# Routing row numbers made inside the first attention's turns, and 2048 rows of the routed table for each expert

## The chip, the cores and the metric

The program runs on one core of one Trainium2 chip. The metric is the device time of one execution in microseconds (us); the median of the runs is taken. TensorE is called PE, its weight loads PEld, VectorE DVE, ScalarE ACT, GpSimd POOL and SyncE SP.

## The reference

`x` is 2048 tokens of 256 numbers, the context 1601 rows of 256. Four layers are added to `x` in turn: a one-head attention with a layer norm, a mixture of experts, a two-way attention with a gate, and a gated linear layer. The change lies in the second:

```python
logits = xf @ router_w.T + expert_bias          # 2048 x 8
rw, sel = jax.lax.top_k(logits, TOPK)           # the two best experts of 8
rw = jax.nn.softmax(rw)
combine = jnp.einsum('tk,tke->te', rw, one_hot(sel, E))
def body(acc, ew):
    e1, e3, e2, cw = ew
    return acc + cw[:, None] * _ffn(xf, e1, e2, e3), None
out, _ = jax.lax.scan(body, zeros, (w1, w3, w2, combine.T))
out = out + shared                              # two shared experts, all tokens
```

`_ffn(x, w1, w2, w3)` is `silu(x @ w1.T) * (x @ w3.T) @ w2.T` with a hidden width of 512.

## The kernel before

The kernel is written engine by engine; every stage is a `Block`, and all five engines wait for one another at its end (a barrier). Nothing sorts the instructions: each engine runs its own list in the order written, with waits on semaphores. float32 operands are split into a rounded part and a rest (`_hi`, `_lo`), and each product is three matmuls (`mm3`, lines 74 to 78). ACT makes the `_hi`, DVE (or POOL) the `_lo`. Tokens stand in 16 tiles of 128 (`NT`).

The stages, in order:
- The preamble (block at line 2343) loads and splits weights, takes row statistics, and folds two weight pairs into `EW` (ACT, line 2398), kept in on-chip memory until the last stage.
- `ingest` turns the tokens. Two calls of `static_pass` follow (line 871): "f0" makes Q and a token product, "kv0" makes K and V. `static_pass` has a parameter `on_sync`, a function run by SP inside the block, which no call uses here.
- `first_attention` (line 915) runs `turns_all` = 21 turns. In turn i, PE makes the scores of tile i, transposes and weights those of tiles i-1 and i-2, joins the context of tile i-3 (`join`, which waits for `cx_split`), turns tile i-5 (`turn_tokens`, which waits for DVE's `added`) and makes its router logits (`logits`). Turns 16 to 20 have no scores left; they drain the pipeline. POOL's list in a turn is `split(i-3)` (lines 1108, 1110, gives `cx_split`), `add(i-4)`, then `inverse` for tile i-3 and for tile i-4 (its last instruction is line 1101). DVE takes the maxima, makes the `_lo` of the weights (`low`, line 1140), and runs `join`, `token_low` and others between them. SP loads the shared expert's weights and then clears the routed table in HBM, 6144 rows by 12 DMAs of 512 KB (`clear_table`, line 2523).
- `moe_phase` (line 1220) first has a block of its own for the routing, for all 16 tiles at once: DVE finds the two best experts, two matmuls count the tokens ahead (lines 1269, 1270), and a chain of small DVE instructions gives each token its two row numbers `pos` and each 256-row tile its expert (`table`). An expert's rows begin where those of the expert ahead of it end, rounded up to 256, so no row number is known before all 2048 tokens are counted. Then `shared_expert` runs on PE, ACT and DVE, while POOL scatters the tokens into the table, 32 indirect DMAs (line 1337).
- `routed_experts` (line 572) runs 23 tiles of 256 rows, each with the weights of its expert read from HBM; SP reads `table` (line 614) and issues the loads. `closing_expert` gathers the results, and `cross_phase` is the second half of the kernel.

Places that the text speaks of:

```python
for i in range(turns_all):                      # POOL, before
    if real(i - 3): split(i - 3)
    if real(i - 4): add(i - 4)
    if real(i - 3): inverse(i - 3, MV, RSTD, SHIFT, stat1, inv1)
    if real(i - 4): inverse(i - 4, MV2, R2, H2, stat2, inv2)
```

Of the kernel before, what the change touches and what calls it, by code (L numbers as in the profile page):

```python
# [13 lines left out]
I32 = mybir.dt.int32  # L14
# [20 lines left out]
NR = (2 * S + E * (RT - 1)) // RT  # L35

# [44 lines left out]
def build(nc, A, out):  # L81
    top = ExitStack()
    with top:
# [23 lines left out]
        EW = sb(top, "EW", [P, 2, DC * D])  # L107
# [63 lines left out]

        def request_shared(ctx, tag, e, raw):
# [7 lines left out]
        def shared_expert(tag, raw, loads, XT_hi, XT_lo, on_pool=None, after=None):  # L180

            NB, FC, TB = S // 512, F // P, 4
            W = DC * F * 2 + FC * D
            with ExitStack() as ctx:
# [4 lines left out]
                (whi, wlo, hd, sd, gd, ghi, glo, yd, yf) = sems(  # L189
                    ctx, " ".join(tag + s for s in "whi wlo hd sd gd ghi glo yd yf".split()))  # L190
# [13 lines left out]
                if on_pool:  # L204
                    blk.gpsimd(on_pool)

                @blk.scalar
                def _(act):
                    for k in range(3):
                        act.wait_ge(loads[k], 16)  # L210
                        act.activation(piece(w_hi, k), piece(raw, k), ACT.Copy).then_inc(whi, 1)

# [17 lines left out]
                def _(dve):  # L230
                    for k in range(3):
                        dve.wait_ge(whi, k + 1)
                        dve.tensor_tensor(piece(w_lo, k), piece(raw, k), piece(w_hi, k).bitcast(F32),
                                          ALU.subtract).then_inc(wlo, 1)

# [13 lines left out]
                    def block(b, first):  # L249
                        for c in range(FC):  # L250
# [7 lines left out]
                            if c == 1 and not first:  # L258
                                add(b - 1)
                    block(0, True)  # L260
# [4 lines left out]
                    if after:  # L265
                        after(dve, yf, NB + 1)

                @blk.tensor
                def _(pe):
# [14 lines left out]
                    def result(b, c):  # L284
# [3 lines left out]
                        for t in range(TB):  # L288
                            m = mm3(pe, wide[:, 512 * t:512 * t + D], g_hi[:, c, t * P:(t + 1) * P],
# [5 lines left out]
                    def block(b, first):  # L295
                        for c in range(FC):
                            hidden(b, c)
                            if first and c == 2:
# [273 lines left out]
        def routed_experts(table, rows_in, rows_out):  # L572
# [6 lines left out]
            with ExitStack() as ctx:  # L579
# [30 lines left out]
                def _(sp):  # L610
                    start_loads(sp)

                    def load(j, par, first):
                        e = sp.value_load(table[0:1, ds(j, 1)] if not first else table[0:1, j:j + 1], min_val=0, max_val=E - 1)
                        sp.wait_ge(td, j + 1)
                        sp.dma_start(xr[:, par, :, :], rows_in[ds(j * RT, RT), :].rearrange("(t p) d -> p t d", p=P))\
# [298 lines left out]
        def first_attention(Q_hi, Q_lo, scale, K_hi, K_lo, V_hi, V_lo, wof, router, Fx, XT_hi, XT_lo, LG, on_sync):  # L915
# [7 lines left out]
            with ExitStack() as ctx:  # L923
# [22 lines left out]
                turns_all = nq + 5  # L946
                blk = ctx.enter_context(nc.Block())
                blk.sync(on_sync)
# [14 lines left out]
                def _(pe):  # L963
                    def scores(i, g):
                        x = slice(i * P, (i + 1) * P)
                        keys = slice(512 * g, 512 * g + widths[g])
                        mm3(pe, wide[:, keys], Q_hi[:, 0, x], Q_lo[:, 0, x], K_hi[:, 0, keys], K_lo[:, 0, keys],
# [45 lines left out]

                    for i in range(turns_all):
                        if real(i):
                            if i:
                                pe.wait_ge(exp_done, i)
                            for g in range(G):
                                scores(i, g)
                        elif i == nq:  # L1020
                            pe.wait_ge(exp_done, nq)
# [69 lines left out]
                def _(pool):  # L1091
# [31 lines left out]
                    for i in range(turns_all):  # L1123
# [6 lines left out]
                        if real(i - 4):  # L1130
                            inverse(i - 4, MV2, R2, H2, stat2, inv2)

                @blk.vector
                def _(dve):
# [54 lines left out]

                    for i in range(turns_all):  # L1190
                        if real(i):
# [3 lines left out]
                        if real(i - 1):  # L1195
                            low(i - 1, 0)
                        if real(i - 3):
                            join(i - 3)
                        if real(i - 1):
                            low(i - 1, 1)  # L1200
                        if real(i - 3):
                            partial(i - 3, Fx, added, stat1)
                        if real(i - 5):
                            token_low(i - 5)
                        if real(i - 3):
                            aggregate(i - 3, MV, stat1)
                        if real(i - 1):
                            low(i - 1, 2)
                        if real(i - 4):
                            partial(i - 4, X, residual, stat2)  # L1210
                        if real(i - 2):
                            finish(i - 2)
                        if real(i - 4):
                            aggregate(i - 4, MV2, stat2)
                        if real(i - 1):
                            low(i - 1, 3)
                        if real(i - 5):
                            keep_logits(i - 5)

        def moe_phase(ph, w12, pos, table, XT_hi, XT_lo, XN, LG, raw, loaded):  # L1220


            rows_out = nc.dram_tensor("routed_results", (NR * RT, D), F32, kind="Internal").ap()
            with ExitStack() as ctx:
                rank = sb(ctx, "rank", [P, NT, E])
                ranki = sb(ctx, "ranki", [P, NT, E], I32)
                t3, LG2, oh1, oh2, before, slot = (sb(ctx, n, [P, NT, E]) for n in
                                                   ("t3", "LG2", "oh1", "oh2", "before", "slot"))
                chosen = sb(ctx, "chosen", [P, NT, E], F32R)
                m1, m2, tm, dd, ex = (sb(ctx, n, [P, NT]) for n in ("m1", "m2", "tm", "dd", "ex"))  # L1230
                count_e, tiles_e, first_e, end_e = (sb(ctx, n, [P, E]) for n in ("cnt", "tls", "fst", "end"))
                lim = sb(ctx, "lim", [P, E, E])
                limi = sb(ctx, "limi", [P, E, E], I32)
# [1336 lines left out]
```

## Time and profile before

| | us |
|---|---|
| median of 3 runs | 1175.74 (1174.08 to 1176.74) |
| profiled execution, its own time | 1173.96 |
| its span in the trace | 1172.3 |
| PE busy | 1046.8 (89% of the span) |
| DVE busy | 712.2 (61%) |
| ACT busy | 510.7 (44%) |
| POOL busy | 352.5 (30%) |

The span is what the trace covers; the execution's own time is 1.7 us longer. Busy counts computing instructions, and the issue of DMAs is not in it. The share is a mean over stages with different limits: what a change in one stage is worth is read in that stage.

### The profile page before, as it was taken

The numbers are of one execution on the slowest core, as the hardware profiler recorded it, in microseconds if no ns is written. First come the engines' busy times: TensorE is split into PE (matmuls) and PEld (weight loads), VectorE is DVE, ScalarE is ACT, GpSimd is POOL, SyncE is SP. The second block draws the span as 40 slices with busy tenths as digits, with TensorE's granted clock in tenths as the row PEclk, the third lists the DMA queues.
The fourth block names the chain that finished last, engine by engine and source line by source line (L and its number), as shares of the span: only waits on it lengthen the run. The fifth ranks groups of instructions, "written<-read, shape, count | busy, mean of one in ns | idle before, by whom it ended". The sixth has DMA issues, their size and how long they took to land. (4 is left out here: it accounts for less than half of the span.)

```text
span 1172.3 us, 20171 instructions
## 1 busy us (share of the span) xinstructions
PE 1046.8 (89%) x7272; PEld 964.4 (82%) x7272; DVE 712.2 (61%) x1679; ACT 510.7 (44%) x1039; POOL 352.5 (30%) x576
## 2 busy tenths in 40 slices
PE   2889999529959999999699999999999999999994
PEld 2779999518849999999587889889898999999983
DVE  4547777353338888888467545545545666666652
ACT  3435666312236666666244543333343443433331
POOL 2032454527100000000561200000014757666530
PEclk9899999759979999999799999999999999999985
DMA  6043000002057667775420420000000111111000
GB/s 204 1 133 137 1 2 1 1 19 99 28 190 236 228 220 231 245 233 172 127 80 4 141 46 1 1 1 1 1 1 15 22 25 23 28 28 29 10 10 10
DMA packets 67498, 87.47 MB, mean 75 GB/s; under 512 B 5664, under 2 KB 48288, under 8 KB 67424
## 3 DMA queue, kind: packets, MB, share of 16 engines
q1 hardware_dynamic: 49056, 61.57, 16.4%
q0 software_dynamic: 15536, 22.81, 6.7%
q10 hardware_dynamic: 2832, 2.10, 0.6%
q8 instruction: 46, 0.75, 0.3%
q14 instruction: 28, 0.23, 0.1%
HBM read 63.66 MB, written 22.81 MB: 74 GB/s over the span
## 5 line engine op out<-in xcount | busy, mean ns | idle before, releaser
L1792 ACT ACTIVATE XT_lo<-bank 128x512 fp32r<-128x512 f32 x116 | 64.0, 554 | 168.3 <-PE bank L1550 168.3
L76 PE MATMUL bank<-V_hi,XT_lo 128*128 128x256 f32 x416 | 123.8, 298 | 1.0 <-DVE XT_lo L2074 1.0
L78 PE MATMUL bank<-V_hi,XT_lo 128*128 128x256 f32 x416 | 117.2, 282 | 0.0
L77 PE MATMUL bank<-V_lo,XT_lo 128*128 128x256 f32 x416 | 117.2, 282 | 0.0
L2074 DVE TENSOR_TENSOR XT_lo<-bank,XT_lo 128x512 fp32r<-128x512 f32 x116 | 73.2, 632 | 66.8 <-ACT XT_lo L1792 66.5
L76 PE MATMUL bank<-rx_hi,rw_hi 128*128 128x256 f32 x368 | 106.9, 291 | 4.2 <-DVE rw_lo L687 4.2
L77 PE MATMUL bank<-rx_lo,rw_hi 128*128 128x256 f32 x368 | 104.7, 285 | 0.0
L78 PE MATMUL bank<-rx_hi,rw_lo 128*128 128x256 f32 x368 | 104.7, 284 | 0.0
L2079 DVE TENSOR_REDUCE part<-wide 128x1 f32<-128x512 f32 x116 | 72.6, 626 | 48.7 <-PE wide L78 45.6
L76 PE MATMUL wide<-K_hi,XT_hi 128*128 128x512 f32 x232 | 93.0, 401 | 3.4 <-issue 2.4
L687 DVE TENSOR_TENSOR rw_lo<-rraw,rw_hi 128x1024 fp32r<-128x1024 f32 x72 | 87.9, 1222 | 11.0 <-ACT rw_hi L647 11.0
L637 POOL DMA_DIRECT2D routed_results<-rys x23 | 16.6, 720 | 242.5 <-DVE rys L710 242.5
L78 PE MATMUL wide<-K_hi,XT_hi 128*128 128x512 f32 x232 | 88.2, 380 | 0.0
L77 PE MATMUL wide<-K_lo,XT_hi 128*128 128x512 f32 x232 | 88.2, 380 | 0.0
L76 PEld LDWEIGHTS bank<-V_hi,XT_lo 128*128 128x128 f32 x416 | 78.6, 189 | 4.2 <-DVE XT_lo L2074 2.5
L1798 ACT ACTIVATE Fx<-wide,nmax 128x1024 f32<-128x1024 f32 (+1 forms) x58 | 58.6, 1010 | 53.1 <-DVE nmax L2086 53.1
L77 PEld LDWEIGHTS bank<-V_lo,XT_lo 128*128 128x128 f32 x416 | 79.2, 190 | 0.4
L78 PEld LDWEIGHTS bank<-V_hi,XT_lo 128*128 128x128 f32 x416 | 78.4, 188 | 0.0
L647 ACT ACTIVATE rw_hi<-rraw 128x1024 fp32r<-128x1024 f32 x72 | 75.6, 1050 | 0.5 <-DMA rraw<-w2T 0.5
L76 PEld LDWEIGHTS bank<-rx_hi,rw_hi 128*128 128x128 f32 x368 | 71.2, 193 | 4.6 <-issue 4.6
L77 PEld LDWEIGHTS bank<-rx_lo,rw_hi 128*128 128x128 f32 x368 | 71.3, 194 | 0.0
L78 PEld LDWEIGHTS bank<-rx_hi,rw_lo 128*128 128x128 f32 x368 | 71.2, 193 | 0.0
(433 smaller groups left out, 3299.3 us busy)
## 6 DMA issues: line engine op xcount, KB each, us to landing
rraw<-w1T SPq DMA_DIRECT2D x24, 512.0 KB, 5.3
rraw<-w3T SPq DMA_DIRECT2D x24, 512.0 KB, 5.1
rraw<-w2T SPq DMA_DIRECT2D x24, 512.0 KB, 3.9
routed_rows<-zeros SPq DMA_DIRECT2D x12, 512.0 KB, 7.9
rxr<-routed_rows SPq DMA_DIRECT2D x24, 256.0 KB, 4.2
routed_results<-rys POOLq DMA_DIRECT2D x23, 256.0 KB, 4.4
XT_hi<-queries POOLq DMA_DIRECT2D x16, 256.0 KB, 3.2
X<-x ACTq DMA_DIRECT2D x4, 512.0 KB, 14.3
```

Source lines behind the costliest of these rows:

```text
L76: pe.matmul(out, wh, xh, start=first, stop=False)
L77: pe.matmul(out, wh, xl, start=False, stop=False)
L78: return pe.matmul(out, wl, xh, start=False, stop=last)
L637: pool.dma_start(rows_out[ds(j * RT, RT), :].rearrange("(t p) d -> p t d", p=P), ys[:, par, :].rearrange("p (t d) -> p t d", d=D)).then_in ...
L647: act.activation(w_hi[:, par, k * DC * F:(k + 1) * DC * F], raw[:, k * DC * F:(k + 1) * DC * F], ACT.Copy).then_inc(whi, 1)
L687: dve.tensor_tensor(w_lo[:, par, k * DC * F:(k + 1) * DC * F], raw[:, k * DC * F:(k + 1) * DC * F], w_hi[:, par, k * DC * F:(k + 1) * DC * ...
L1792: act.activation(weights(g, nk, 0), transposed(g, nk), ACT.Copy).then_inc(sem["high"], 1)
L1798: m = act.activation(prob(i % 2, a, b), wide[:, a:b], ACT.Exp, bias=nmax[:, 0:1], scale=scale, accum_out=rsum[:, half, i:i + 1])
L2074: dve.tensor_tensor(weights(g, nk, 1), transposed(g, nk), weights(g, nk, 0).bitcast(F32), ALU.subtract).then_inc(sem["low"], 1)
L2079: dve.reduce_max(part[:, g:g + 1], wide[:, 512 * g:512 * g + min(512, n - 512 * g)], AX).then_inc(sem["chain"], 1)
```

## The change

Each expert now owns 2048 rows of the table, so that an expert's first row is known from the start and a token's row number needs only the tokens ahead of it. The table grows from 6144 to 16640 rows (8 x 2048 and 256 rows of zeros for unused tiles). Four parts follow.

1. Row numbers are made for four tiles at a time. A class `Routing` cuts the chain into 20 small DVE instructions (`link`, k = 0 to 19) and a count on PE of 8 matmuls (`count`, between links 11 and 12). For tiles 0 to 11 they stand in the attention: 6 links in turns 9, 10, 13, 14, 17, 18 and 8 links in turns 11, 15, 19, with the count at the head of the latter. For tiles 12 to 15 they stand in `shared_expert`, with the table of tiles (`tabulate`) and the mixing weights (`weights`). The routing block is gone.
2. The scatters of tiles 0 to 7 (16 of 32) stand at the end of POOL's turns 12 to 19, two in each.
3. The table is cleared earlier, by SP inside the block of "f0", with 33 DMAs (32 of 512 KB and one of 256 KB). POOL waits for them ahead of the first scatter, in turn 12.
4. `EW` no longer stays on chip: ACT stores it to HBM at the end of the preamble and waits for that, and SP loads it back in `cross_phase`. SP reads a second table (`row_table`) for each tile of the routed experts.

```diff
+ROWS = E * S + RT
...
+            def count(self, pe, b, bank):
+                pe.wait_ge(self.step, STEPS * b + 12)
+                m = self.chosen[:, :, :].rearrange("p i e -> p (i e)")
+                pe.matmul(bank[:, 0:4 * E], self.below[:, :], m, start=True, stop=False)
+                for i in range(1, 4):
+                    pe.matmul(bank[:, i * E:4 * E], self.ones[:, :], m[:, 0:(4 - i) * E], start=False, stop=False)
+                for i in range(4):
+                    r = pe.matmul(bank[:, 4 * E:5 * E], self.ones[:, :], m[:, i * E:(i + 1) * E], start=False, stop=i == 3)
+                r.then_inc(self.ranked, 1)
...
+            def scatter(self, pool, i, k, pos, rows, rows_in):
+                pool.wait_ge(self.step, STEPS * (i // 4) + (17 if k == 0 else 20))
+                pool.indirect_dma_start(rows_in[:, :], bass.IndirectOffsetOnAxis(ap=pos[:, k, i:i + 1], axis=0),
+                                        rows[:, i * D:(i + 1) * D], None).then_inc(scattered, 16)
...
+                @blk.gpsimd
+                def _(pool):
...
+                    for i in range(8, NT):
+                        for k in range(2):
+                            R.scatter(pool, i, k, pos, XN, rows_in)
...
+                    split(0)
+                    split(1)
+                    route(0, 7)
...
+                            if first and c == 1:
+                                R.count(pe, 3, ranks)
...
+                        at = slice(j, j + 1) if first else ds(j, 1)
+                        e = sp.value_load(table[0:1, at], min_val=0, max_val=E - 1)
+                        r = sp.value_load(row_table[0:1, at], min_val=0, max_val=ROWS - RT)
...
                     for i in range(turns_all):
+                        if i and i <= nq:
+                            pe.wait_ge(exp_done, i)
+                        if i >= 11 and (i - 11) % 4 == 0:
+                            R.count(pe, (i - 11) // 4, ranks)
...
                             inverse(i - 4, MV2, R2, H2, stat2, inv2)
+                        if real(i - 12) and i - 12 < 8:
+                            if i == 12:
+                                pool.wait_ge(R.cleared, all_cleared)
+                            for k in range(2):
+                                R.scatter(pool, i - 12, k, pos, Fx, rows_in)
...
                         if real(i - 1):
                             low(i - 1, 0)
+                        route(i, 0)
                         if real(i - 3):
                             join(i - 3)
                         if real(i - 1):
                             low(i - 1, 1)
+                        route(i, 1)
...
+                    act.wait_ge(fold_kept, 2)
+                    act.dma_start(folded_dram, EW[:, :, :].rearrange("p e n -> p (e n)")).then_inc(fold_stored, 16)
+                    act.wait_ge(fold_stored, 16)
...
+            def clear_rows(sp, de):
+
+                for r in range(0, ROWS, P * FR):
+                    n = min(P * FR, ROWS - r) // P
+                    sp.dma_start(rows_in[r:r + P * n, :].rearrange("(p r) d -> p r d", p=P),
+                                 zeros[:, :].unsqueeze(1).to_broadcast([P, n, D])).then_inc(cleared, 16)
+            static_pass("f0", NT, XT_hi, XT_lo, fc_products, None, fc_out, (q_products, q_hi, q_lo), on_sync=clear_rows)
...
-                sp.wait_ge(cleared, 16 * n)
```

How SP's list stands before, from the end of the preamble to the end of the first attention (the branches are block entries; `L948` enters the attention's block):

```order
L2343 UNCONDITIONAL_BRANCH
L948 UNCONDITIONAL_BRANCH
L131 DMA sraw<-w1T 128x2x512
L131 DMA sraw<-w3T 128x2x512
L131 DMA sraw<-w2T 128x4x256
L2523 DMA routed_rows<-zeros 512x1x256 x12
L923 UNCONDITIONAL_BRANCH
```

And with the change, where `L137` enters the block of "f0", `L1088` leaves it, and `L1166` enters the attention's:

```order
L2482 UNCONDITIONAL_BRANCH
L137 UNCONDITIONAL_BRANCH
L2632 DMA routed_rows<-zeros 512x1x256 x32
L2632 DMA routed_rows<-zeros 256x1x256
L1088 UNCONDITIONAL_BRANCH
L1166 UNCONDITIONAL_BRANCH
L132 DMA sraw<-w1T 128x2x512
L132 DMA sraw<-w3T 128x2x512
L132 DMA sraw<-w2T 128x4x256
L1139 UNCONDITIONAL_BRANCH
```

The clears stand in another block, ahead of the loads, and there are 33 in place of 12.

POOL's list before, from the last `inverse` of one turn of the attention over the `split` and `add` of the next:

```order
L1097 TENSOR_SCALAR R<-MV 128x1
L1099 TENSOR_TENSOR R<-R,mhalf 128x1
L1101 TENSOR_SCALAR H<-MV,R 128x1
L1108 CAST cx_hi<-cx 128x128
L1110 TENSOR_TENSOR cx_lo<-cx,cx_hi 128x128
L1116 TENSOR_TENSOR Fx<-Fx,rows 128x256
```

And with the change, between turns 12 and 13 and likewise up to turn 19:

```order
L1318 TENSOR_SCALAR R<-MV 128x1
L1320 TENSOR_TENSOR R<-R,mhalf 128x1
L1322 TENSOR_SCALAR H<-MV,R 128x1
L258 DMA routed_rows<-Fx,pos 16640x256 x2
L1329 CAST cx_hi<-cx 128x128
L1331 TENSOR_TENSOR cx_lo<-cx,cx_hi 128x128
L1337 TENSOR_TENSOR Fx<-Fx,rows 128x256
```

Two indirect DMAs of POOL stand between the end of one turn and the split that the next turn's join waits for.

## Rows read from the trace of the kernel before

**Rows 1.** Stretches: length; busy PE, PEld, DVE, ACT, POOL; clock; DMA share; GB/s.

```profile
42.00:61.00 19.00, 17.57 (x146) 17.43 (x147) 9.77 (x25) 3.09 (x8) 0.00 (x0) 1.00 0.01 1
...
75.50:92.80 17.30, 12.35 (x62) 10.22 (x63) 9.63 (x23) 5.54 (x12) 9.34 (x4) 0.90 0.99 333
105.00:205.00 100.00, 99.16 (x730) 91.33 (x728) 75.77 (x232) 64.41 (x142) 49.49 (x117) 1.00 0.00 1
...
236.40:259.00 22.60, 0.66 (x2) 0.50 (x2) 14.90 (x63) 4.06 (x6) 3.48 (x7) 0.50 0.02 6
259.00:331.00 72.00, 69.81 (x384) 60.43 (x384) 27.23 (x49) 18.68 (x33) 31.86 (x31) 0.98 0.17 57
```

**Rows 2.** Timeline around the routing block: start us, us, instruction, idle before and its releaser.

```profile
236.24 0.17 DVE L1188 TENSOR_TENSOR LG<-bank,rows 128x8 f32<-128x8 f32 x1 [1.53 <-PE bank L78]
255.45 2.95 ACT L211 ACTIVATE s0w_hi<-sraw 128x1024 fp32r<-128x1024 f32 x3 [10.38 <-PEq L1224]
259.01 0.79 PE L76 MATMUL bank<-XT_hi,s0w_hi 128*128 128x512 f32 x1 [13.18 <-DVE s0w_lo L233]
```

**Rows 3.** Timeline of SP's queue at the head of the attention (the longer row merges twelve).

```profile
75.50 0.38 SPq L131 DMA_DIRECT2D sraw<-w1T  x1
76.95 17.27 SPq L2523 DMA_DIRECT2D routed_rows<-zeros  x12
76.95 1.36 SPq L2523 DMA_DIRECT2D routed_rows<-zeros  x2
89.84 2.91 SPq L2523 DMA_DIRECT2D routed_rows<-zeros  x2
```

**Rows 4.** SP's waits: line, released by, us in total, times, longest.

```profile
SPq L873 <- PEq L873: 32.8, 2, 18.0
SPq L923 <- DMA routed_rows<-zeros: 5.9, 1, 5.9
```

**Rows 5.** POOL's indirect DMAs in the shared expert: the group (ns min/median/max), and one.

```profile
L1337 POOL DMA_INDIRECT routed_rows<-Fx,pos x32: 959/963/1677, 256.6 to 299.1; - x32
260.11 0.96 POOL L1337 DMA_INDIRECT routed_rows<-Fx,pos  x1 [0.30 <-issue]
```

**Rows 6.** Timeline of POOL and PE in one full turn of the attention.

```profile
155.94 0.27 POOL L1101 TENSOR_SCALAR H<-MV,R 128x1 f32<-128x1 f32 x1
156.15 0.29 POOL L1108 CAST cx_hi<-cx 128x128 fp32r<-128x128 f32 x1
156.53 0.46 POOL L1110 TENSOR_TENSOR cx_lo<-cx,cx_hi 128x128 fp32r<-128x128 f32 x1
157.43 0.36 PE L76 MATMUL bank<-W_hi,cx_hi 128*128 128x256 f32 x1
```

**Rows 7.** Timeline of POOL, PE and DVE in turns 16 and 17, without scores.

```profile
207.14 0.27 POOL L1101 TENSOR_SCALAR H<-MV,R 128x1 f32<-128x1 f32 x1
208.24 0.39 PE L76 MATMUL bank<-W_hi,cx_hi 128*128 128x256 f32 x1 [0.58 <-POOL cx_lo L1110]
216.78 0.48 DVE L1169 SCALAR_TENSOR_TENSOR Fx<-bank,RI,Fx 128x256 f32<-128x256 f32 x1 [2.58 <-PE bank L78]
```

**Rows 8.** Timeline of two small matmuls of PE at the full clock.

```profile
153.31 0.25 PE L76 MATMUL bank<-W_hi,XT_hi 128*128 128x8 f32 x1
153.42 0.25 PE L77 MATMUL bank<-W_lo,XT_hi 128*128 128x8 f32 x1
```

**Rows 9.** Preamble's last ACT and POOL work, and a 512 KB store's landing time (DMA issues).

```profile
27.87 0.60 ACT L2398 ACTIVATE EW<-bank 128x512 f32<-128x512 f32 x1 [1.28 <-PE bank L78]
30.47 1.04 POOL L165 TENSOR_TENSOR RSTD<-RSTD,mhalf 128x4 f32<-128x4 f32 x1
queries<-K_hi POOLq DMA_DIRECT2D x2, 512.0 KB, 3.3
```

**Rows 10.** Timeline of SP's queue at the head of the routed experts.

```profile
332.15 0.46 SPq L131 DMA_DIRECT2D sraw<-w2T  x1
333.49 0.37 SPq L616 DMA_DIRECT2D rxr<-routed_rows  x1
```

More of the change, by code:

```diff
@@ L35 @@
 NR = (2 * S + E * (RT - 1)) // RT
+ROWS = E * S + RT
+STEPS = 20
 def pairs(eng, n, body):
@@ L178, in request_shared, with shared_expert @@
             return loaded
-        def shared_expert(tag, raw, loads, XT_hi, XT_lo, on_pool=None, after=None):
+        def shared_expert(raw, loads, XT_hi, XT_lo, R, pos, back_pos, w12, table, row_table, XN, rows_in):
+            tag = "s0"
             NB, FC, TB = S // 512, F // P, 4
@@ L211, in _ @@
                         act.activation(piece(w_hi, k), piece(raw, k), ACT.Copy).then_inc(whi, 1)
+                    act.wait_ge(spread, 1)
+                    act.activation(ex[:, :], dd[:, :], ACT.Exp).then_inc(powered, 1)
                     def hi(n0, c):
@@ L230, in _, with split @@
                 def _(dve):
-                    for k in range(3):
+                    def split(k):
                         dve.wait_ge(whi, k + 1)
@@ L234, in _, with route, weights @@
                                           ALU.subtract).then_inc(wlo, 1)
+                    def route(first, last):
+                        for k in range(first, last):
+                            R.link(dve, 3, k, pos, ranks)
+                    def weights(k):
+                        if k == 0:
+                            r = dve.tensor_scalar(one[:, :], ex[:, :], 1.0, None, ALU.add)
+                        elif k == 1:
+                            r = dve.reciprocal(w12[:, 0, :], one[:, :])
+                        else:
+                            r = dve.tensor_tensor(w12[:, 1, :], ex[:, :], w12[:, 0, :], ALU.mult)
+                        r.then_inc(weighed, 1)
+                        dve.wait_ge(weighed, k + 1)
@@ L259, in block @@
                                 add(b - 1)
+                            if first and c == 0:
+                                route(7, 12)
+                            if first and c == 1:
+                                route(12, 14)
+                                route(14, 17)
+                            if first and c == 2:
+                                route(17, 20)
+                                dve.wait_ge(R.step, STEPS * 4)
+                            if first and c == 3:
+                                for k in range(6):
+                                    tabulate(k)
+                            if b == 1 and c != 1:
+                                for k in {0: range(6, 10), 2: range(10, 15), 3: range(15, 20)}[c]:
+                                    tabulate(k)
+                            if b == 2 and c == 0:
+                                dve.wait_ge(powered, 1)
+                                for k in range(3):
+                                    weights(k)
+                            if b == 2 and c == 2:
+                                for k in range(20, 24):
+                                    tabulate(k)
                     block(0, True)
@@ L297, in block @@
                             hidden(b, c)
+                            if first and c == 1:
+                                R.count(pe, 3, ranks)
                             if first and c == 2:
```

341 lines of the change are left out of this document (200 added, 141 removed).

## The prediction

> **What bounds the kernel now.** I read the stretches of the span first, then the timelines where an engine stands, then the waits. PE bounds: it works 99.16 of the 100 us from 105 to 205 (the attention's full turns) and 69.81 of the 72 us of the shared expert [rows 1]. A large hole lies between them. The last router logits are on chip at 236.24 + 0.17 = 236.41, and PE starts the shared expert at 259.01 [rows 2], after doing 0.66 us of work in 22.6 [rows 1]. In that hole DVE runs the routing chain, 63 instructions in 14.90 us, 0.24 us each [rows 1]. This hole is what the change can win. Two engines that seem free must be watched, since the change gives them work. SP issues the 12 clears at 76.95 and is held 17.27 us by them [rows 3], with the DMA engines 99% busy at 333 GB/s [rows 1]. POOL is busy only half the time in the full turns, but its last instruction of a turn (line 1101) and the split that the next turn's join needs follow one another with no gap, 156.15 to 156.53 + 0.46 = 156.99, and PE begins the join at 157.43 [rows 6]: 0.44 us of slack. Without scores there is none: PE stood 0.58 us for `cx_lo` in turn 16, and DVE stood 2.58 us for PE's join in turn 17 [rows 7].
>
> **The change, part by part.** The sum is made against the profiled execution (its own time 1173.96 us, span 1172.3); the median of the runs, 1175.74, is 1.8 above it.
>
> (a) *The hole.* The routing block goes. The attention ends at a barrier, and ACT can split the expert's weights at once: its loads were issued at 75.50 [rows 3]. At the other barrier of this kind ACT starts at 255.45, about 0.5 us after DVE's last instruction, and PE 3.56 us behind ACT (259.01 - 255.45) [rows 2]. So PE starts at 236.41 + 0.5 + 3.6 = 240.5 in place of 259.0: **-18.5**. The bounds are near: -19 with no barrier cost, and -16 if the barrier costs ACT 3 us in place of 0.5, since this one closes a stage with many more semaphores to clear.
>
> (b) *The clears in "f0".* The block of "f0" lasts as long as SP waits in it today, 18.0 us [rows 4]; SP does nothing there. With the change SP issues 33 clears, 32.5 in 512 KB units, and the barrier at the end of the block waits for SP too, though nobody in the block needs the zeros. What SP pays is the row of the clears: the first two took 1.36 us together, two late ones 2.91 (1.46 each), and 15 transfers of 512 KB (3 loads, 12 clears) took 75.50 to 94.22 = 18.7 us [rows 3]. The further 17.5 at 1.44 us, the slope of the late ones, give 25.2, together 43.9 us. The block lasts 43.9 in place of 18.0: **+25.9**. The lower bound: the last completion came 5.9 us after the last issue [rows 4], so SP leaves with some 4 us of data in flight, and at a slightly better rate this is +21; the upper, all at 1.46 and the block's exit late, +29. PE stands through it, and its clock should fall: in the hole of today the clock is 0.50, which is the 1.2 GHz level, and the shared expert behind it has a mean of 0.98 over 72 us [rows 1], which is 0.02 x 72 = 1.4 us of full-clock work lost. I put the same ahead of "kv0": **+1.4** (0 to 3).
>
> The Trainium skill, "DMA: Bandwidth & Descriptors", section "Anatomy of one DMA — SWDGE (gpsimd) path", speaks against this term: dispatch costs some 50 ns, and many descriptors can be emitted before their cost shows up. By it SP would be out of "f0" long before 18 us and (b) would be 0; the row of 1.46 us for each clear speaks for the other, for this queue once it is full, and the measurement is taken.
>
> (c) *The scatters in the turns.* A scatter takes 0.96 us and an issue gap of 0.30 [rows 5], so two are 2.52 us, ahead of the next turn's split. Turns 12 to 17 issue scatters ahead of a split (turns 13 to 18). Three of those splits are in full turns, where 0.44 us is slack: 2.1 us each, 6.3, since the loop (split, join, statistics, inverse, scatters, split) repeats every turn. The very first pays some 0.5 more: the longest scatter is 1.677 [rows 5]. In the drain there is no slack: 3 x 2.5 = 7.6. The pair of turn 18 delays an `add` that has some slack: 1.5 of 2.5. The pair of turn 19 ends before PE's last logits. Together **+15.9**. The bounds: if only the drain pays, +8; if each scatter takes the 1.68 us of the slowest [rows 5], 14 of them cost 0.7 more each, +26.
>
> That half of the scatters is done early wins nothing by itself: today the last starts at 299.1 [rows 5], and the shared expert runs to 331.
>
> (d) *Links and counts in the turns.* A link costs DVE up to 0.24 us (the mean of the routing chain). DVE works 75.77 of 100 us there [rows 1], so the time fits, but link 0 stands ahead of `join`, on which `turn_tokens` of PE waits. I count one link, 0.2, in each of seven turns, and the rest hidden in DVE's waits for ACT: 1.4. A count is 8 matmuls at 0.11 us [rows 8], 0.9; in turn 11 it is paid, in turns 15 and 19 PE stands for POOL's split anyway. With 0.3 for the wait of link 12 on the count: **+2.6** (1 to 6).
>
> (e) *The shared expert.* One count more, on PE's path: **+0.9**. The 13 links and 24 steps of the table lie in DVE's 45 idle us of 72 [rows 1], 5 or 6 in each piece of 4 us; if that cover were too thin, PE would stand for `gate`, 1 us in each of four or five pieces.
>
> (f) *The stores and loads of* `EW`. ACT ends the second fold at 28.47, a store of 512 KB lands in 3.3 [rows 9], with its issue about 32.3 to 33, against POOL's last instruction at 31.51, which ends the preamble today [rows 9]: **+1.3** (0 to 3). The load back is issued in `cross_phase` a dozen turns ahead of its use: 0.
>
> (g) *SP's second table.* One table is read between the issue that ends at 332.61 and the one at 333.49 [rows 10], 0.9 us; a second adds as much at the head of the routed experts, where PE waits for these loads: **+0.9**. Later tiles are loaded a tile ahead: 0.
>
> Sum: -18.5 + 25.9 + 1.4 + 15.9 + 2.6 + 0.9 + 1.3 + 0.9 = **+30.4**. On 1173.96 this is 1204.4 us.
>
> **The rivals.**
> - *SP's queue takes the clears at the pace of the first two*, 0.68 us each: 33 take 22.4 us, the block grows by 4.4 in place of 25.9, and the clock has less time to fall. The sum is smaller by 21.5 + 1.4: +7.5, 1181.5 us. For: nothing was in flight ahead of these clears. Against: 8 of 12 were slow, and 17 MB at 333 GB/s is 51 us. 8%.
> - *POOL is slower beside a busy DVE.* In the shared expert DVE works 27.23 of 72 us, in the turns 76 of 100 [rows 1]; the slowest scatter took 1.677 us there. If most in the turns are nearer to it than to the median, (c) is +22 to +26 and PE, idle 2 to 3 us in each turn, may get windows at the lower clock: +37 to +42, 1211 to 1216 us. 15%. [...]
> - *The other sign: an instruction that issues a DMA gives its queue back at once.* Then neither SP in "f0" nor POOL between turns holds anybody; (b), its clock and (c) are 0, and the sum is 30.4 - 27.3 - 15.9 = -12.8: 1161 us. The point from which it decides: the terms other than (b) and (c) make -12.8, so the change is faster by more than 0.2% (2.3 us, about what a measurement of this kernel can tell from no change) if (b) and (c) together cost under 10.5. Against: SP's wait for the last clear began at 94.22, after the issues, and POOL's scatters stand 1.26 us apart although nothing else holds them. 5%.
>
> **How the numbers follow.** My case has 72%: +30.4, with (b) -5 to +3, (c) -8 to +4, (d) to +3, which do not all fall together: 1192 to 1211. The range takes in most of the second rival and leaves out the first and third, 13%, and the ends: 1188 to 1215. Faster: the third rival, 0.05. Same: 0.02, between the first and the third. Slower: 0.93.
>
> **What would show it.** SP: the clears from about 42 to 86 us, the last ones 1.4 us apart, and the stretch of "f0" 44 us long with PE idle from 60 on. PE's clock at 0.50 at the start of "kv0". POOL: two indirect DMAs between line 1322 and line 1329 in turns 12 to 17, and PE idle some 2 us ahead of each join from turn 13 on, released by POOL `cx_lo`; full turns of 10.7 in place of 8.5 us. PE idle 4 to 5 us, not 22.6, ahead of the shared expert. If "f0" still lasts 18 us, (b) is wrong; if the turns from 13 on keep their 8.5 us, (c) is.

## The result, and the profile after

The change makes the kernel **slower by 51 us**: 1225.68 us median (1220.74 to 1228.68, 10 runs) against 1174.84 for the kernel before (10 runs), ratio 1.0435, 95% interval 1.0414 to 1.0457. The prediction was 1204.4 us (1188 to 1215): the sign was right, the time lies 11 us above the range. The profiled execution is 1229.18 us, with a span of 1227.5; before it was 1173.96 and 1172.3. So its differences add up to 55.2 us, 4 more than those of the medians.

The stretches answer to [rows 1]. Columns: length; busy PE, PEld, DVE, ACT, POOL; granted clock; DMA share; GB/s. They are f0, kv0, the turns with scores in three pieces, the drain, the hole, and the shared expert.

```profile
43.60:90.50 46.90, 19.88 (x144) 19.69 (x144) 9.64 (x24) 3.08 (x8) 0.00 (x0) 0.68 1.00 334
90.50:117.30 26.80, 25.83 (x120) 25.68 (x120) 6.63 (x20) 6.20 (x20) 0.00 (x0) 0.50 0.16 53
117.30:182.98 65.68, 60.42 (x398) 54.31 (x399) 44.97 (x127) 34.98 (x78) 28.35 (x51) 0.94 0.08 25
182.98:230.40 47.42, 45.13 (x321) 41.42 (x320) 34.64 (x121) 27.58 (x61) 21.07 (x49) 0.96 0.00 1
230.40:272.50 42.10, 31.63 (x192) 29.03 (x190) 21.04 (x79) 17.10 (x38) 21.85 (x39) 0.84 0.07 23
272.50:310.30 37.80, 20.80 (x110) 18.49 (x110) 12.71 (x56) 7.83 (x17) 23.37 (x42) 0.67 0.09 31
310.30:316.00 5.70, 1.09 (x3) 0.91 (x4) 3.50 (x9) 2.95 (x3) 1.82 (x6) 0.50 0.02 4
316.00:391.80 75.80, 69.97 (x391) 60.81 (x389) 35.96 (x96) 19.50 (x34) 14.57 (x15) 0.97 0.11 36
```

Start with the second row, for which the prediction had allowed 0 to 3 us. The same 120 matmuls of kv0 took 14.8 us before. They now take 26.8, at a clock of 0.50 (1.2 GHz) from end to end, with PE busy 96% of the time. PE hardly waits for anything in it: the work itself runs at half speed.

```profile
60.70:75.50 14.80, 13.84 (x120) 13.73 (x120) 6.63 (x20) 6.21 (x20) 0.00 (x0) 1.00 0.01 2
```

That row is kv0 in the same view of the kernel before. The wait ahead of it was predicted. First SP's queue in the timeline, to be read against [rows 3], then PE's wait for the block's end (PEq is PE's sequencer), among the waits between 40 and 120 us:

```profile
43.57 46.27 SPq L2632 DMA_DIRECT2D routed_rows<-zeros  x33
```

```profile
PE bank L78 <- PEq L1088: 27.1, 1, 27.1
```

33 clears hold SP 46.27 us, 1.40 each; the block lasts from 43.62 to 90.55, 46.9 us, against 18.1 before (42.65 to 60.74). PE stands 27.1 us, and that stand is what comes ahead of the slow kv0.

In the attention the spacing of POOL's `cx_lo` tells what each turn costs (8.53 us in a full turn before, 7.87 and 6.27 for the last two splits). Splits 9 to 15 now come 12.92, 11.53, 12.18, 12.30, 14.54, 10.49 and 10.82 us after one another. Two kinds of turn are longer. This is a scatter turn, to be read against [rows 6]:

```profile
229.72 0.27 POOL L1322 TENSOR_SCALAR H<-MV,R 128x1 f32<-128x1 f32 x1
230.59 1.26 POOL L258 DMA_INDIRECT routed_rows<-Fx,pos  x1 [0.60 <-issue]
232.16 0.98 POOL L258 DMA_INDIRECT routed_rows<-Fx,pos  x1 [0.30 <-issue]
233.13 0.31 POOL L1329 CAST cx_hi<-cx 128x128 fp32r<-128x128 f32 x1
233.53 0.46 POOL L1331 TENSOR_TENSOR cx_lo<-cx,cx_hi 128x128 fp32r<-128x128 f32 x1
234.04 0.58 PE L78 MATMUL bank<-W_hi,cx_hi 128*128 128x256 f32 x1 [2.55 <-POOL cx_lo L1331]
```

`cx_hi` started 0.21 us behind `H`; it now starts 3.41 behind, and PE stands 2.55 us for it, in place of the 2.1 that were forecast. The other kind is the count turn, which I had at 1.2 us:

```profile
207.49 0.18 DVE L230 TENSOR_TENSOR chosen<-oh 128x32 fp32r<-128x32 f32 x1
207.82 0.25 PE L249 MATMUL wide<-chosen,below 128*128 128x32 f32 x1 [1.69 <-DVE chosen L230]
207.92 0.47 PE L251 MATMUL wide<-chosen,ones 128*128 128x24 f32 x3
208.25 0.59 PE L253 MATMUL wide<-chosen,ones 128*128 128x8 f32 x4
208.70 0.48 PE L78 MATMUL wide<-K_hi,Q_hi 128*128 128x512 f32 x1
208.95 0.19 DVE L233 TENSOR_TENSOR before<-wide,carry 128x32 f32<-128x32 f32 x1 [1.20 <-PE wide L253]
...
212.75 0.16 DVE L1376 TENSOR_REDUCE a0top<-a0part 128x1 f32<-128x4 f32 x1
```

The count stands ahead of the scores in PE's program and needs the last link of the turn before. DVE issues that link at the very end of its turn, so PE, which is a little ahead of DVE, stands 1.69 us; with the 0.9 of the count every score is 2.6 us later. Behind the stand the clock falls too: from 210.3 to 213 us it is 0.50, and the scores of 512 columns there take 0.63 us in place of 0.40. DVE, in order, has `a0top` 4.26 us after `H` (that starts at 208.49), where it was 1.14 behind the `H` of [rows 6]. The split comes 4.4 us late.

The hole, to be read against [rows 2], and the head of the routed experts, against [rows 10]:

```profile
310.30 0.17 DVE L1414 TENSOR_TENSOR LG<-bank,rows 128x8 f32<-128x8 f32 x1 [1.53 <-PE bank L80]
311.41 2.95 ACT L320 ACTIVATE s0w_hi<-sraw 128x1024 fp32r<-128x1024 f32 x3 [3.10 <-PEq L1139]
314.91 0.80 PE L78 MATMUL bank<-XT_hi,s0w_hi 128*128 128x512 f32 x1 [4.66 <-DVE s0w_lo L344]
```

```profile
389.28 0.46 SPq L132 DMA_DIRECT2D sraw<-w2T  x1
391.79 0.41 SPq L831 DMA_DIRECT2D rxr<-routed_rows  x1
```

From the last logits to PE's first matmul it is 4.4 us in place of 22.6.

**Where the 55.2 us are.** Each value is the difference of one event's time between the two traces. f0's first matmul is 1.0 late; kv0's first 29.8 (f0 +28.8); the loads at the head of the attention 41.8 (kv0 +12.0); the first `cx_lo` 43.5 (first turns +1.7); the last logits 74.1 (turns +30.6); the shared expert's first matmul 55.9 (hole -18.2); its end, by SP's next loads, 57.1 (+1.2); the first matmul behind the routed experts' weight split 57.6 (+0.4); the end 55.2 (-2.4).

The last of these terms needs a landmark of its own: SP's load of the gate weights `WgT` in `cross_phase`, here before, in the change, and in run 7 of the experiments.

```profile
L1482 SPq DMA_DIRECT2D sraw<-L_xattn_WgT x1: 368/368/368, 643.1 to 643.1; - x1
L1608 SPq DMA_DIRECT2D sraw<-L_xattn_WgT x1: 368/368/368, 700.1 to 700.1; - x1
L1611 SPq DMA_DIRECT2D sraw<-L_xattn_WgT x1: 368/368/368, 631.8 to 631.8; - x1
```

From there to the end of the span it is 529.2 us before, 527.4 in the change, and 519.5 to 527.4 in the twelve experiments, none of which edits anything there. So spans can differ by some us for a reason that lies outside the stages changed. Where that matters below, the time of the last router logits is given as well.

### The profile page after: what moved, and what is told of

The parts are those of the page before. It is cut to its first block and busy times, and to the rows that moved or that the text cites. A ratio compares the mean times of both kernels' runs of the same rounds, so it can differ in the third digit from the quotient of the medians.

```text
span 1227.5 us, 20413 instructions
## 1 busy us (share of the span) xinstructions
PE 1075.8 (88%) x7302; PEld 992.3 (81%) x7302; DVE 718.6 (59%) x1735; ACT 511.2 (42%) x1039; POOL 352.7 (29%) x579
## 3 DMA queue, kind: packets, MB, share of 16 engines
q1 hardware_dynamic: 60032, 72.84, 18.5%
## 5 line engine op out<-in xcount | busy, mean ns | idle before, releaser
L902 DVE TENSOR_TENSOR rw_lo<-rraw,rw_hi 128x1024 fp32r<-128x1024 f32 x72 | 87.9, 1222 | 10.9 <-ACT rw_hi L862 10.8
```

Source lines behind the costliest of these rows:

```text
L902: dve.tensor_tensor(w_lo[:, par, k * DC * F:(k + 1) * DC * F], raw[:, k * DC * F:(k + 1) * DC * F], w_hi[:, par, k * DC * F:(k + 1) * DC * ...
```

## The experiments

Two theories stand against each other on each point. By mine (theory A), as the trace after reads, kv0 is slow because PE stood ahead of it, scatters cost by their place, and count turns by the late link. By the rivals the clears' traffic slows kv0, a scatter costs wherever it stands, and the count costs by itself. The runs of kernels before that stand beside the experiments have medians of 1173.1 (runs one to four), 1174.4 (five to eight) and 1172.8 (nine to twelve).

**1. All clears in the attention.** Undoes the move out of which (b) comes.

```
-                blk.sync(start_loads)
+                @blk.sync
+                def _(sp):
+                    start_loads(sp)
+                    clear_rows(sp)
...
-            static_pass("f0", ..., on_sync=clear_rows)
+            static_pass("f0", ...)
```

> All 33 clears are issued by SP in the first attention, behind its loads; nothing else is changed. Theory A (what the trace of the change shows): the block of f0 shrinks by its 28.8 us, kv0 by the 12.0 us that its matmuls lose at the granted clock of 0.50, and the first turns by 1.7 us, so 42.5 us less than the change: 1183 us, with f0 18.1 us and kv0 14.8 us long. Rival B (the sizes on record, 25.9 and 1.4): 27.3 us less, 1198 us; kv0 would then be slow for another reason and stay near 26 us. Rival C: SP's 33 clears only move the stand, the attention's own loads or the scatters of turn 12 wait for them: the last of them would land at about 75 + 51 = 126 us, turn 12 is at 190 us, so I expect nothing of it; if it happens POOL's first scatter would show the wait.

Measured: 1182.54 us (four runs, 1179.26 to 1191.39), ratio to before 1.011 (1.0044 to 1.0177), 43 less than the change. SP is held 49.85 us by the 33 clears, beside the turns, and nobody waits. kv0:

```profile
60.30:75.00 14.70, 13.74 (x121) 13.63 (x120) 6.80 (x21) 6.20 (x20) 0.00 (x0) 1.00 0.01 1
```

So the place of the clears accounts for some 43 of the 51 us, not for 27. Of the 42.5 forecast, the 1.7 in the first turns did not come: from the attention's head to the first `cx_lo` it is 23.7 us here, 23.9 in the change and 22.2 before. In the traces the first `cx_lo` is 42.8 us earlier than in the change all the same, since f0 begins 1.6 us earlier, and nothing was changed ahead of it. Two scatter turns took 10.74 and 10.72 us here, and 12.18 and 12.30 in the change, from the same instructions. The stretch of the two turns here, then each of them in the change:

```profile
190.60:212.10 21.50, 17.42 (x125) 15.89 (x126) 13.54 (x50) 9.16 (x21) 12.91 (x25) 1.00 0.07 26
```

```profile
233.50:245.70 12.20, 10.14 (x62) 9.29 (x62) 6.94 (x26) 5.00 (x11) 6.45 (x12) 0.86 0.07 23
245.70:258.00 12.30, 9.98 (x52) 9.44 (x53) 5.26 (x23) 4.16 (x11) 6.43 (x12) 0.71 0.06 22
```

PE stands for `cx_lo` in both kernels, but in these turns its clock falls only in the change; why is not shown.

**2. and 12. Twelve, and twenty, of the clears in f0**, the others in the attention: the call of `clear_rows` in f0 ends behind the 12th or the 20th, the other starts there.

> 12 of the 33 clears are issued in f0, the other 21 in the first attention. Theory A (SP is held by each clear once its queue is full, and the end of f0 waits for SP only beyond the 18.1 us that its own work takes): 12 clears hold SP about 17 us, f0 stays at 18.1 to 19.5 us, PE does not stand and keeps its clock, and the time is that of the kernel with no clear in f0, 1183 to 1185 us. Rival B (traffic in f0 and kv0 lowers the clock or slows the evictions whatever PE does): the remaining data of the 12 clears runs into kv0 and kv0 is again 20 us or more, 1190 us or more.

> 20 of the 33 clears in f0, 13 in the attention. Theory A (SP is held 1.46 us by each further clear: 15.6 us for 12, 46.3 for 33): SP is held 27.3 us, f0 lasts 28 in place of 18 us, PE stands 10 us and kv0 runs at 0.50: 10 + 12 + 1.7 on top of 1182.5: 1206 us. Rival B (sizes on record, clock worth 1.4): 1194 us. Rival C (the hold begins only when far more than 20 are out): f0 18 us and 1182 us.

Measured: 1180.05 us, ratio 1.0081 (1.0047 to 1.0114), with twelve; 1204.19, ratio 1.0258 (1.0226 to 1.0291), with twenty. SP's queue of the one with twelve, then of the one with twenty, and PE's first matmul of kv0 there:

```profile
42.62 15.62 SPq L2635 DMA_DIRECT2D routed_rows<-zeros  x12
```

```profile
43.30 27.34 SPq L2635 DMA_DIRECT2D routed_rows<-zeros  x20
71.35 0.55 PE L78 MATMUL bank<-CT_hi,W_hi 128*128 128x256 f32 x1 [10.87 <-PEq L1088]
```

SP is held 15.6, 27.3 and 46.3 us by 12, 20 and 33 clears: 1.46 for each further one. What lies under f0's own 18 us costs nothing. Then the time has a step: eight clears more than twelve hold PE 10.9 us and cost 24, because kv0 (26.8 us at 0.50) comes on top.

**3. and 8. PE works while SP clears**: the change as it is, with 120 and with 133 matmuls in f0 that nobody reads.

```
+                    if tag == "f0":
+                        pe.wait_ge(de, n - 3)
+                        for k in range(120):
+                            pe.matmul(ring[0][:, 0:512], src_hi[:, 0, 0:P], src_hi[:, 0, 0:512], start=True, stop=True)
```

> The change as it is, with 120 matmuls of 512 columns more at the end of PE's part of f0, into a free bank, that nobody reads (about 27 us of work): PE works while SP issues the clears. f0 keeps its 47 us. Theory A (kv0 is slow because PE stood 28 us ahead of it and its granted clock had fallen to 0.50): with PE at work the clock is 1.00 in kv0, kv0 takes 14.8 in place of 26.8 us and the first turns give back 1.7: 13.7 us less than the change, 1212 us. Rival B (the DMA traffic of the clears lowers the clock, or kv0 waits for data): kv0 stays near 26.8 us and the time at 1226 us. Rival C (the sizes on record): 1.4 us less, 1224 us.

> As the run with 120 matmuls more in f0, with 133, so that PE stands under 1 us ahead of kv0 in place of 3.4. The clears and their traffic are unchanged. Theory A (a stand of some us just ahead of kv0 takes the clock down, and kv0's work does not bring it back): now the clock stays at 1.00, kv0 takes 14.8 to 16 us and the time is 11 to 13 us less, 1212 to 1214 us. Rival B (the clears' traffic does it): the clock falls at 92 us again, kv0 takes 25 us, 1225 us.

Measured: 1225.43 us with 120, no gain at all, and 1209.64 with 133 (two runs). The first looked like the end of my theory. It stands with this row, PE's first matmul of kv0, and the stretches beside it:

```profile
90.83 0.36 PE L78 MATMUL bank<-CT_hi,W_hi 128*128 128x256 f32 x1 [3.36 <-PEq L1088]
```

```profile
62.00:90.50 28.50, 25.47 (x113) 20.76 (x111) 0.00 (x0) 0.00 (x0) 0.00 (x0) 1.00 1.03 344
90.50:105.00 14.50, 14.17 (x73) 14.20 (x74) 3.74 (x11) 3.49 (x11) 0.00 (x0) 0.56 0.25 84
```

The filling work ended 3.36 us too early. The clock, 1.00 up to there, fell at 92 us and kv0 took 25 us. With 133 (in that run PE stood 0.30 us) the same stretch has the clock at 1.00, with as many bytes on the way, and kv0 took 14.8 us:

```profile
62.00:90.50 28.50, 28.50 (x133) 23.80 (x132) 1.18 (x3) 0.34 (x1) 0.00 (x0) 1.00 1.04 344
90.50:105.50 15.00, 14.70 (x117) 13.87 (x116) 5.11 (x16) 5.09 (x16) 0.00 (x0) 1.00 0.27 90
```

So the traffic alone does not take the clock down, and a stand of 27 us is not needed: one of 3.4 us just ahead of kv0 is enough, at least beside the traffic. Of the 16 us that run 8 saves, 12.0 are kv0's; the rest lies in the turns and behind them. The first claim of my expectation ("with PE at work the clock is 1.00") was wrong for a stand that I had left in.

**9. and 11. A stand with no clears**: as run 1, with 66, and with 13, small copies by ACT at the end of f0, each behind the last.

```
+                    if tag == "f0":
+                        for k in range(66):
+                            act.activation(scratch[:, :], ident[:, :], ACT.Copy).then_inc(idle, 1)
+                            act.wait_ge(idle, k + 1)
```

> As the kernel with all clears in the attention (1182.5 us), and ACT does 66 small copies one after the other at the end of f0, into a tile that nobody reads, so that f0 lasts some 25 to 30 us longer with nobody on DMA and PE standing. Theory A (a stand takes the clock down and kv0's work does not bring it back, clears or no clears): kv0 26.8 us long at a granted clock of 0.50, so 12.0 + 1.7 us on top of what f0 grew by: about 1224 us for a growth of 28. Rival B (the stand does it only together with the DMA traffic of the clears): kv0 stays near 15 us, about 1210 us.

> As the run with 66 copies by ACT, with 13, so that f0 grows by 3 to 5 us. Theory A (the run with 120 matmuls more lost 11 us in kv0 after a stand of 3.4 us, so a short stand just there is enough): kv0 near 25 us at 0.50, 1182.5 + 4 + 11: 1197 us. Rival B (it was the clears' traffic that turned a short stand into a slow kv0): kv0 near 15 us, 1186 us.

Measured: 1213.34 and 1196.27 us (two runs each). The growth of f0 was 24 us with 66 copies, less than I had assumed, and by theory A that is 1182.5 + 24 + 13.7 = 1220; the profiled run is 1217.6. What decides is kv0, of the long stand, then of the short one with PE's first matmul:

```profile
85.10:111.80 26.70, 25.83 (x120) 25.65 (x120) 6.63 (x20) 6.18 (x20) 0.00 (x0) 0.50 0.00 1
```

```profile
63.60:89.90 26.30, 25.35 (x120) 25.19 (x120) 6.63 (x20) 6.20 (x20) 0.00 (x0) 0.51 0.00 1
```

```profile
63.66 0.36 PE L78 MATMUL bank<-CT_hi,W_hi 128*128 128x256 f32 x1 [3.79 <-PEq L1088]
```

No data is on the way, and kv0 is slow in both. A stand of 3.8 us costs 11.5 us more behind it, in kv0 (26.3 us, 14.8 in run 1). The traffic is out: it is neither needed nor enough.

**4. All scatters in the shared expert**, on top of run 1: the `scatter` calls leave POOL's loop over the turns, and the shared expert does tiles 0 to 15.

> As the kernel with all clears in the attention, and with all 32 scatters in the shared expert, none in the turns; links and counts stay. Theory A (the scatters stand on POOL ahead of the split that the join waits for, and cost 3.0 + 3.7 + 3.8 + 1.6 + 2.6 + 4.5 us in the turns 13 to 18, by the spacing of the splits in the trace of the change): 19 us less than with them, 1164 us, which is faster than the kernel before by 11 us. Rival B (the size on record, 15.9): 1167 us. Rival C (the turns are longer because of DVE's links and PE's counts): no difference to the kernel with the clears in the attention, 1183 us. The 32 scatters at 1.26 us take 40 us of the shared expert's 72, so nothing is added there.

Measured: 1162.64 us, ratio 0.9907 (0.9878 to 0.9936): 20 less than run 1, and faster than before. In the traces it is less: the last router logits come 15.2 us earlier than in run 1 (247.6 against 262.8), and the spans differ by 14.9. The splits 9 to 15 come 12.93, 8.32, 8.86, 8.65, 12.94, 7.86 and 6.32 us apart. Without scatters every turn is back within 0.4 us of its old length but two, and those are the count turns, each 4.4 us too long. This separates (c) from (d).

**5. The scatters between `add` and the first inverse**, on top of run 1.

```
                         if real(i - 4):
                             add(i - 4)
+                        if real(i - 12) and i - 12 < 8:
...
+                                R.scatter(pool, i - 12, k, pos, Fx, rows_in)
                         if real(i - 3):
                             inverse(i - 3, MV, RSTD, SHIFT, stat1, inv1)
```

> As the kernel with all clears in the attention (1182.5 us), and on POOL the two scatters of a turn stand between add and the first inverse, and no longer behind the second inverse. Theory A (what costs is their place: between the end of add and the arrival of MV POOL is idle 3.1 us in a full turn, and two scatters take 2.5): the turns are 8.5 to 8.9 us again, as with all scatters late, and only the drain, where POOL has less idle time, keeps 1 to 3 us: 1163 to 1167 us. Rival B (each scatter costs POOL's chain its 1.26 us wherever it stands): the turns stay at 10.7 us and the time at 1182 us.

Measured: 1165.11 us, ratio 0.9921 (0.9895 to 0.9946). The last router logits come at 250.1 us, so against run 4 the same 16 instructions in the same turns cost 2.5 us, in place of 15.2 (2.5 in place of 20 by the medians). POOL in one turn:

```profile
191.19 0.74 POOL L1343 TENSOR_TENSOR X<-X,Fx 128x256 f32<-128x256 f32 x1
192.09 1.10 POOL L258 DMA_INDIRECT routed_rows<-Fx,pos  x1 [0.16 <-issue]
193.50 0.96 POOL L258 DMA_INDIRECT routed_rows<-Fx,pos  x1 [0.30 <-issue]
194.89 0.23 POOL L1321 TENSOR_SCALAR RSTD<-MV 128x1 f32<-128x1 f32 x1 [0.43 <-DVE MV L1407]
```

POOL still waits 0.43 us for `MV` behind both scatters: they fill the hole that is there anyway (3.33 us in run 4).

**6. Counts, links from 12 on, and scatters a turn later**, on top of run 1: PE counts in turns 12, 16 and 20, so the links 6 to 11 are a turn old; the scatters stay behind the inverses.

```
-                        if i >= 11 and (i - 11) % 4 == 0:
-                            R.count(pe, (i - 11) // 4, ranks)
+                        if i >= 12 and (i - 12) % 4 == 0:
+                            R.count(pe, (i - 12) // 4, ranks)
```

> As the kernel with all clears in the attention (1182.5 us); the counts and the links from 12 on come one turn later (turns 12, 16, 20) and the scatters one turn later (13 to 20), still behind the inverses. Theory A (a count turn costs 4.4 us, because PE stands 1.7 us for the last link of the turn before, works 0.9, and its clock dips): with the links done a turn ahead only the count and link 12 are left, 1.5 us, so 2.9 less in each of two turns; one split fewer is delayed by scatters, 2.1 less: 1174 us. Rival B (the cost of a count turn is the count itself and the wait of the scores for the bank): the two count turns keep 4.4 us, and only the one split is gained: 1180 us.

Measured: 1174.66 us, ratio 1.0011 (0.999 to 1.0033), 8 less than run 1, the number of theory A. The trace says that this is partly luck: the last logits come only 5.8 us earlier (257.0 against 262.8), and 5.1 of the 8.1 us between the spans lie behind the load of `WgT`. The count turn and the one behind it take 18.1 us in place of 24.4, but the scatters, a turn later, cost more behind them.

**7. and 10. The version that beats both kernels, twice.** Run 7 is runs 5 and 6 together; run 10 is runs 4 and 6 together.

> Both edits together: clears in the attention, scatters between add and the first inverse, counts, late links and scatters one turn later. Theory A: the gains add, 1164 less 5.8: 1157 to 1160 us, faster than both kernels. Rival B (with the scatters out of the way another wait, DVE's links or ACT, takes their place): 1164 us or more.

> Clears in the attention, all 32 scatters in the shared expert, counts and late links one turn later. Theory A (the two costs are separate): 1162.6 less twice 2.9, so 1157 us, 1 or 2 us beside the version with scatters behind add (1155.5), since that one still paid a little in turn 13 and in the drain, or nothing. Rival B (half of the scatters early does win something in the shared expert): 1160 us or more. Rival C (scatters behind add still cost 2 to 3 us): 1153 us.

Measured: 1155.53 us, ratio 0.9855 (0.9823 to 0.9887), for run 7, and 1155.88, ratio 0.9862 (0.9824 to 0.99), for run 10. The count turn of run 7 on PE, with no wait ahead of the count:

```profile
171.80 0.26 PE L249 MATMUL wide<-chosen,below 128*128 128x32 f32 x1
171.91 0.48 PE L251 MATMUL wide<-chosen,ones 128*128 128x24 f32 x3
172.25 0.59 PE L253 MATMUL wide<-chosen,ones 128*128 128x8 f32 x4
172.69 0.48 PE L78 MATMUL wide<-K_hi,Q_hi 128*128 128x512 f32 x1
```

`chosen` was ready at 165.64 + 0.18. The two splits around it are 8.32 and 9.75 apart, 18.07 us for what took 12.93 + 8.32 = 21.25 in run 4: a count turn costs 1.0 in place of 4.2. The turns from split 8 on, with the counts in them, add up to within 3 us of those before, and the clock over the count (171.5 to 173 us) is 1.00. Scatters in the turns are worth nothing: done early at almost no cost, or all late, the time is the same.

Not all of the gain on the kernel before is the routing's. The spans differ by 18.7 us (1153.6 against 1172.3). The loads behind the shared expert (`w2T`) start 11.6 us earlier (320.6 against 332.2): 6.0 later at the last logits (242.2 against 236.2), 17.6 won from there on. Another 7.4 of the 18.7 lie behind the load of `WgT` (521.8 us in place of 529.2), where no experiment changed anything, and where the change itself put only the load of `EW` in place of the copy kept on chip. For run 10 the two parts are 12.5 and 6.2 us. So moving the routing ahead of the shared expert is worth about 12 us here, and what the other 6 or 7 come from stays open.

## Why the prediction was right in sign and wrong in size

The clock behind the stand and the count turns are the two steps that failed; the other terms are given with them.

- **(a) The hole, -18.5.** Right: -18.2. The barrier to ACT's first split is 0.9 us and ACT to PE 3.5.
- **(b) The clears in f0, +25.9.** Right in mechanism, small by 2.9: +28.8. SP is held 46.3 in place of 43.9 us. Runs 2 and 12 give nearly the slope I had used, 1.46 against 1.44. The start was too low: I let 15 transfers pass in 18.7 us, three loads among them that held SP under 0.5 us each (0.38 the first, [rows 3]), where 12 clears alone take 15.6 and 15 would take 20.0. The rival of the fast pace and the rival of the free queue are both out: 12, 20 and 33 clears hold SP 15.6, 27.3 and 46.3 us. The Trainium skill, "DMA: Bandwidth & Descriptors", section "Anatomy of one DMA — SWDGE (gpsimd) path", gives the dispatch on that path as about 50 ns. The clears are issued by SP, not by GpSimd, and do not cost so little: even the first two took 0.68 us each [rows 3].
- **(b) Its clock, +1.4 (0 to 3).** This is the step that failed most: it measured **+13.7**, 12.0 in kv0 and 1.7 in the first turns. Only the 12.0 are sure to come from the stand: kv0 is 10.6 to 12.0 us longer in every run with a stand of 3.4 us or more and in none without, while the first turns were also 1.2 to 1.6 us longer in runs 1, 4, 5 and 10, where kv0 was fast. I read the price of a cold clock from the shared expert [rows 1], where the level comes back within some us, and carried it to kv0. The sentence "I put the same ahead of kv0" assumed that the price belongs to the stand. It depends on the work behind it: in kv0 the level never came back, in any of the five kernels where PE had stood 3.4 us or more (the change and runs 3, 9, 11, 12).
- **(c) The scatters, +15.9.** Right in mechanism, near in size. Without clock effects scatter turns are 10.7 us long, as forecast (run 1), and the splits come 14.3 us later in all than with no scatter (run 4); with the drain behind them the spans differ by 14.9, the medians by 20. The 14.3 are spread otherwise than forecast: the last two splits pay 4.2 and 4.6 us, not 2.5, and the turn of the second count is 1.6 shorter than without scatters. In the profiled run of the change the turns took about 4.7 us more than in run 1; its clock was at 0.86 and 0.71 in turns where run 1 kept 1.00. The prediction had a loss by the clock in the turns only in its second rival. The rival of a slow POOL gave a time nearer to the result (up to 1216), for the wrong reason: scatters took 1.26 and 0.98 us, where in the shared expert the median was 0.96 and the slowest 1.68.
- **(d) Links and counts, +2.6 (1 to 6).** The second step that failed: it measured about **+9.3**. Two count turns cost 4.4 us each, and the links ahead of them 0.5 in all. The count was priced by its matmuls. I did not ask when its last input is made, and by whom: DVE's last link of the turn, on an engine that is behind PE. The count of turn 15 was said to be free, since PE stands for the split there anyway; the waits added up instead (14.54 us in that turn of the change, 12.94 in run 4 without any scatter).
- **(e) +0.9 and (g) +0.9.** 1.2 at the shared expert's end, and 1.2 on SP, of which 0.4 reached PE. **(f) +1.3:** 1.0; but f0's start lies between 42.0 and 43.6 us in kernels that are the same up to there, so this agreement shows little.
- **Not in the sum: -2.4** behind the routed experts. Of it 1.8 lie behind the load of `WgT`. In the cross phase two tiles take 27.9 us in place of 28.1, and nearly the same is seen in runs 1, 7 and 10. That stretch differs by up to 7.9 us among the kernels of this record with the new routing. No run was made for it, and there is one trace of the kernel before; it stays open.

The sum by terms: predicted 30.4; clock of kv0 and the first turns +12.3, turns +12.1 (30.6 against 15.9 + 2.6, of it 6.7 in counts and links, the rest clock and drain), f0 +2.9, the rest -2.5, which gives 55.2. The sign was not luck: the terms that were sized too small all make the change slower.

## What to carry to other kernels

Before work is put into a block, ask what the block's end waits for: 33 DMA issues that nobody there needed held every engine at the barrier, while the same issues beside the attention were free. An addition to a pipelined loop is priced by its place in the order of its engine, against the idle time that the trace shows at that place: sixteen scatters, 2.5 us for two, cost 15.2 us or 2.5 us in all, and 0.9 us of matmuls cost 4.2 or 1.0. The price of letting PE stand is read from the stage that follows, not from another one. And before a gain is put down to an edit, look at a landmark in front of the stages that nobody edited: 7.4 of run 7's 18.7 us lay there.

## What was not expected of the hardware

- TensorE's granted clock did not come back in kv0 although PE was busy 96% of it: 0.50 to 0.51 for 26 to 27 us, with DMA at 53 GB/s or at 1. In run 3 PE was busy 10.00 of the 10 us from 95 to 105, and the clock stayed at 0.50. The stage consists of matmuls of 256 and 128 columns. With the clock high at its start, it kept 1.00 for 15 us (before, runs 1, 2, 8, 10). A stand of 0.3 to 0.8 us ahead of it did no harm, 3.4 and 3.8 us did. f0, all of 256 columns, began at 0.50 in the change and had 1.00 from 49.6 us on. Behind kv0 the clock rose in the attention's first scores, of 512 columns (0.91 from 121 to 122 us), and fell once more before it was 1.00 from 129 us on. The Trainium skill, "TensorE: Matmul & The Clock Gate", section "Part 1: The HAM clock gate (the "warmup" mystery)", states that activity of the matmuls releases the throttle; f0's rows agree, kv0's rows do not. Which property of kv0 does it (its columns, its gaps, its share of weight loads) was not tried.
- SP is held by each clear of 512 KB beyond the first few for 1.46 us, to the end. That is near the rate at which the DMA engines move them: at the 344 GB/s of the rows (share 1.04) 512 KB take 1.52 us.
